# Four graph layers over one adjacency matrix: row turns as DMA transposes, and no barrier before the neighbour codes

## What was changed

Rows of layers two to four are turned by one DMA transpose a tile (`turn_sp`), issued by SyncE, straight into `hT`; layer one keeps its turns on TensorE. `h_hi` and `h_lo` become one tensor, `halves`. The adjacency slots swap places, the first four loads are issued between the stores of the weight parts, and VectorE makes the first two masks between the `low` parts of the splits. The barrier goes; single waits stand for it.

```diff
@@ project_act
-            pipeline(act, [(-1, results), (1, transposed), (4, deviation), (3, high_part)])
+            pipeline(act, [(-1, results)] + ([(1, transposed)] if l == 0 else []) + [(4, deviation), (3, high_part)])
...
+        def turned(l, t, s):
+
+            return S(f"hT{s % 2}"), 8 * (t - s % 2) + 16 + 8 * NT * (l - 1)
...
+        def turn_sp(sp, l, t):
+
+            s = t % 2
+            sp.wait_ge(S("p_lo"), NT * l + t + 1)
+            if t >= 2:
+                if l < 3:
+                    sp.wait_ge(S("p_mm"), NT * l + t - 1)
+                else:
+                    sp.wait_ge(S("f_mm"), t - 1)
+                    sp.wait_ge(S(f"h_out{s}"), parity_count(t, s) - 16)
+            sp.dma_start_transpose(out=hT[:, s], in_=halves[:, s].rearrange("p a b -> p (a b)"))\
+              .then_inc(S(f"hT{s}"), 16)
...
@@ project_pe, products
-                pe.wait_ge(S("p_hT"), b0 + t + 1)
+                if l == 0:
+                    pe.wait_ge(S("p_hT"), t + 1)
+                else:
+                    pe.wait_ge(*turned(l, t, s))
...
-            pipeline(pe, [(1, turn_pe(pe, l)), (0, products)])
+            pipeline(pe, ([(1, turn_pe(pe))] if l == 0 else []) + [(0, products)])
...
@@ aggregate_pe
-            pipeline(pe, [(0, aggregate), (-2, turn), (-3, terms)], stop=NT)
+            pipeline(pe, [(0, aggregate), (-3, terms)], stop=NT)
...
@@ sync
-            for m in (1, 2, 3):
...
+            sp.wait_ge(S("w_tr"), 2 * KT)
+            load_adj(1)
+            store_weights(1)
+            sp.wait_ge(S("w_tr"), 3 * KT)
+            load_adj(0)
+            store_weights(2)
+            turn_masks(0)
+            sp.wait_ge(S("w_tr"), 4 * KT)
+            load_adj(2)
+            store_weights(3)
+            turn_masks(1)
+            load_adj(3)
...
-            pipeline(sp, [(6, load_x1), (-1, store_own)], period=4, begin=2)
+            pipeline(sp, [(6, load_x1), (-1, store_own), (2, turn_h1)], period=4, begin=2, until=NT + 1)
...
             pipeline(sp, [(0, load_own)])
+            for t in range(NT):
+                turn_sp(sp, 2, t)
...
-                    sp.wait_ge(S("p_hT"), 3 * NT + t)
+                    sp.wait_ge(*turned(3, t - 1, t - 1))
...
+                if t < NT:
+                    turn_sp(sp, 3, t)
...
@@ vector
-            everyone(dve, 1)
...
+            make_mask(0, 0)
+            neighbour_sum(0, 0)
+            low(3, wP)
...
+            make_mask(1, 1)
+            neighbour_sum(1, 1)
+            low(4, wT[:, 1])
+            low(5, wT[:, 0])
...
-            pipeline(dve, [(3, make_mask), (1, carry_out), (3, neighbour_sum)], until=NT)
+            pipeline(dve, [(3, make_mask), (1, carry_out), (3, neighbour_sum)], begin=-1, until=NT)
...
@@ tensor
-            everyone(pe, 1)
-            pe.wait_ge(S("cst"), 5)
+            pe.wait_ge(S("wsum"), 1)
+            pe.wait_ge(S("bias1"), 1)
+            pe.wait_ge(S("cst"), 2)
```

More of the change, by code:

```diff
@@ L141, in gnn_program @@
         xn = carve(Z, 16384, [2, D], f32)
-        h_hi = carve(Z, 20480, [2, D], f16)
-        h_lo = carve(Z, 22528, [2, D], f16)
+        halves = carve(Z, 20480, [2, 2, D], f16)
         hT = carve(Z, 24576, [2, 2 * KT, P], f16)
@@ L161, in gnn_program @@
         edge = Z[:, 9600:9600 + 2112].bitcast(f8).rearrange("p (a b c d) -> p a b c d", a=3, b=HALF, d=2)
-        adj_in = [carve(Xf, 22528, [NP], i32), carve(Xf, 0, [NP], i32), carve(Xf, 11264, [NP], i32)]
+        adj_in = [carve(Xf, 11264, [NP], i32), carve(Xf, 0, [NP], i32), carve(Xf, 22528, [NP], i32)]
         h0_all = carve(Xf, 33792, [N], f32)
@@ L240, in gnn_program @@
         block = ctx.enter_context(nc.Block())
-        def everyone(eng, k):
-            eng.drain().then_inc(S("phase"), 1)
-            eng.wait_ge(S("phase"), 4 * k)
         SPLITS = [(0, 0, 0), (1, 1, 1), (2, 3, 2), (3, 4, 0), (4, 5, 0)]
@@ L335, in low_part @@
                 if inner(t, 2):
-                    dve.wait_ge(S("p_tr"), b0 + t - 1)
-                dve.scalar_tensor_tensor(h_lo[:, s, :], xn[:, s, :], 0.0, h_hi[:, s, :], ALU.max, ALU.subtract)\
+                    if l == 0:
+                        dve.wait_ge(S("p_tr"), t - 1)
+                    else:
+                        dve.wait_ge(*turned(l, t - 2, s))
+                dve.scalar_tensor_tensor(halves[:, s, 1, :], xn[:, s, :], 0.0, halves[:, s, 0, :], ALU.max, ALU.subtract)\
                     .then_inc(S("p_lo"), 1)
@@ L394, in high_part @@
                 if inner(t, 2):
-                    act.wait_ge(S("p_tr"), b0 + t - 1)
-                act.activation(h_hi[:, s, :], xn[:, s, :], ACT.Relu).then_inc(S("p_hi"), 1)
+                    if l == 0:
+                        act.wait_ge(S("p_tr"), t - 1)
+                    else:
+                        act.wait_ge(*turned(l, t - 2, s))
+                act.activation(halves[:, s, 0, :], xn[:, s, :], ACT.Relu).then_inc(S("p_hi"), 1)
             def transposed(t, s):
-                act.wait_ge(S("p_tr"), b0 + t + 1)
+                act.wait_ge(S("p_tr"), t + 1)
                 if inner(t, 2):
[L401 to L405, removed]
+                    act.wait_ge(S("p_mm"), t - 1)
                 act.activation(hT[:, s].rearrange("p a b -> p (a b)"), PS[:, s, :].bitcast(f16), ACT.Copy)\
@@ L422, in project_act, with turn_pe @@
             if l == 3:
-                pipeline(act, [(-1, deviation), (-1, high_part), (-2, transposed), (-3, terms)])
+                pipeline(act, [(-1, deviation), (-1, high_part), (-3, terms)])
                 return
-            pipeline(act, [(-1, results), (1, transposed), (4, deviation), (3, high_part)])
-        def turn_pe(pe, l):
-            b0 = NT * l
+            pipeline(act, [(-1, results)] + ([(1, transposed)] if l == 0 else []) + [(4, deviation), (3, high_part)])
+        def turn_pe(pe):
             def turn(t, s):
-                pe.wait_ge(S("p_lo"), b0 + t + 1)
+                pe.wait_ge(S("p_lo"), t + 1)
                 if inner(t, 2):
-                    pe.wait_ge(S("p_hT"), b0 + t - 1)
-                for part, h in enumerate((h_hi, h_lo)):
+                    pe.wait_ge(S("p_hT"), t - 1)
+                for part in range(2):
                     for k in range(KT):
@@ L438, in turn @@
                         ins = pe.transpose(PS[:, s, :].bitcast(f16)[:, c * P:(c + 1) * P],
-                                           h[:, s, k * P:(k + 1) * P], ident_h[:, :])
+                                           halves[:, s, part, k * P:(k + 1) * P], ident_h[:, :])
                 ins.then_inc(S("p_tr"), 1)
             return turn
+        def turn_sp(sp, l, t):
[4 more added lines that the diff above has]
+                    sp.wait_ge(S("p_mm"), NT * l + t - 1)
+                else:
+                    sp.wait_ge(S("f_mm"), t - 1)
+                    sp.wait_ge(S(f"h_out{s}"), parity_count(t, s) - 16)
+            sp.dma_start_transpose(out=hT[:, s], in_=halves[:, s].rearrange("p a b -> p (a b)"))\
+              .then_inc(S(f"hT{s}"), 16)
         def project_pe(pe, l):
@@ L534, in aggregate_pe @@
                 return
-            turn = turn_pe(pe, 3)
             def terms(t, s):
-                pe.wait_ge(S("p_hT"), 3 * NT + t + 1)
+                pe.wait_ge(*turned(3, t, s))
                 if inner(t, 2):
@@ L565, in aggregate_pe @@
             pe.wait_ge(S("fw_lo"), 1)
-            pipeline(pe, [(0, aggregate), (-2, turn), (-3, terms)], stop=NT)
+            pipeline(pe, [(0, aggregate), (-3, terms)], stop=NT)
             pe.wait_ge(S("wt"), 16 * sum(len(MATS[k]) for k in range(1, 4)))
-            turn(NT - 2, 0)
             heads(0)
@@ L572, in aggregate_pe @@
             terms(NT - 2, 0)
-            turn(NT - 1, 1)
             heads(2)
@@ L641, in turn_masks, with store_weights @@
                   .then_inc(S(f"turned{t % 3}"), 16)
-            for m in (1, 2, 3):
+            def store_weights(m):
                 sp.wait_ge(S("w_lo"), m + 1)
@@ L671, in store_own @@
                 sp.dma_start(self_rows[t], stage[:, s, :]).then_inc(S(f"own_out{s}"), 16)
-            for t in range(NT):
+            for t in range(2, NT):
                 turn_masks(t)
-                if t == 0:
-                    sp.wait_ge(S("w_out0"), 32)
-                    sp.wait_ge(S("w_out1"), 48)
+                if t == 2:
+                    load_adj(4)
                 if t + 3 < NT:
@@ L679, in _, with turn_h1 @@
                 if t == 8:
+                    sp.wait_ge(S("w_out0"), 32)
+                    sp.wait_ge(S("w_out1"), 48)
                     load_weights(1)
+            def turn_h1(t, s4):
+                turn_sp(sp, 1, t)
             sp.wait_ge(S("b_s"), NT - 2)
             sp.wait_ge(S("b_rowsum"), NT - 2)
-            pipeline(sp, [(6, load_x1), (-1, store_own)], period=4, until=-1)
+            pipeline(sp, [(6, load_x1), (-1, store_own), (2, turn_h1)], period=4, until=-1)
             sp.wait_ge(S("x_clear"), 1)
```

(38 more changed lines are left out.)

## What the kernel has to compute

```python
h = relu(layernorm(x)); x = x + relu(h @ w_self.T + (adj @ h[:, 0])[:, None] * w_neigh.sum(1))
h = relu(layernorm(x)); agg = mask @ h / deg
x = x + relu(concat([h @ W_self + b_self, agg @ W_nb + b_nb]) @ W_comb + b_comb)
h = relu(layernorm(x)); keep = A & (cumsum(A, axis=1) <= 64); m = keep @ h / cnt
x = x + leaky(h @ W_line.T + b_line) + leaky(m @ W_nb.T + b_nb)
h = relu(layernorm(x)); e = leaky(f1[:, None] + f2[None, :])      # eight heads of 64
x = x + elu(softmax(where(adj, e, -inf)) @ (h @ W))
```

## Baseline

| what | value |
|---|---|
| median of three runs | 1565.16 us |
| the profiled execution, its own time | 1563.31 us |
| its span | 1561.5 us |
| PE (TensorE matmul) busy | 1431.0 us (92%) |
| DVE (VectorE) busy | 1120.3 us (72%) |
| ACT (ScalarE) busy | 807.2 us (52%) |
| chain of waits: L529 (aggregation), L1348 (attention), L461 (products) | 27%, 27%, 18% |
| chain of waits: DMA arena<-arena, L438 (turns) | 5%, 3% |
| turns, L438: instructions | 704 |

### One profiled run, no edit

How to read it: one execution, slowest core, us unless ns; L and a number is a source line. 1 busy time by engine, 2 the same in 40 slices (tenths; PEclk the granted TensorE clock), 3 DMA queues, 4 the chain that set the end, 5 groups by cost and what they waited for, 6 DMA issues and landing times.

```text
span 1561.5 us, 33170 instructions
## 1 busy us (share of the span) xinstructions
PE 1431.0 (92%) x14006; PEld 968.9 (62%) x14006; DVE 1120.3 (72%) x1853; ACT 807.2 (52%) x732; POOL 13.5 (1%) x24
## 2 busy tenths in 40 slices
PE   3996677799999999999999999979999999999996
PEld 2543556544444444444444444537999999999996
DVE  4717777688633333588667777569999999999996
ACT  4645577733300000133201122288899999999970
POOL 0010000000000000000000000001000000000000
PEclk9999798899999999999999999999999999999998
DMA  2375999522130000000001111264230330330210
GB/s 94 103 244 193 292 315 270 127 75 94 55 115 27 27 27 27 14 0 0 27 28 54 54 52 62 75 216 152 58 94 20 76 94 9 87 94 2 57 39 19
DMA packets 137485, 135.38 MB, mean 87 GB/s; under 512 B 104988, under 2 KB 105186, under 8 KB 132236
## 3 DMA queue, kind: packets, MB, share of 16 engines
q1 hardware_dynamic: 137088, 131.68, 28.5%
q10 hardware_dynamic: 288, 2.10, 0.3%
HBM read 91.77 MB, written 34.05 MB: 81 GB/s over the span
## 4 chain that ended last, share of the span: by engine, by line
PE 84%; DVE 6%; DMA 5%; issue 2%; ACT 1%; POOL 0%; SPq 0%; DVEq 0%; ACTq 0%; POOLq 0%
PE PS L529 27%; PE PS L1348 27%; PE PS L461 18%; DMA arena<-arena 5%; PE PS L560 4%; PE PS L438 3%; DVE rows L1103 2%; PE PS L1266 2%; PE PS L1296 1%; PE PS L1311 1%; PE PS L1315 1%; DVE small L997 1%; DVE arena L1186 1%; DVE small L1181 1%; PE PS L1255 0%
## 5 line engine op out<-in xcount | busy, mean ns | idle before, releaser
L1348 PE MATMUL PS<-arena,rows 128*128 128x130 f16 x7744 | 459.7, 224 | 15.0 <-DVE rows L1103 15.0
L1348 PEld LDWEIGHTS PS<-arena,rows 128*128 128x128 fp8e5 x7744 | 458.4, 99 | 16.5 <-DVE rows L1103 16.2
L910 ACT ACTIVATE rows<-arena,small 128x2816 int8<-128x2816 f32 x176 | 448.1, 2626 | 12.6 <-DVE rows L1106 7.0
L529 PE MATMUL PS<-rows,arena 128*128 128x512 f16 x1936 | 422.9, 380 | 5.4 <-DVE rows L363 3.4
L529 PEld LDWEIGHTS PS<-rows,arena 128*128 128x128 bf16 x1936 | 188.3, 98 | 231.1 <-DVE rows L363 3.9
L461 PE MATMUL PS<-arena 128*128 128x512 f16 x1320 | 298.6, 382 | 0.7 <-ACT arena L406 0.7
L461 PEld LDWEIGHTS PS<-arena 128*128 128x128 f16 x1320 | 127.5, 99 | 144.2 <-issue 4.4
L390 ACT ACTIVATE small<-small 128x1 f32<-128x1 f32 x88 | 17.9, 203 | 328.3 <-DVE small L315 328.2
L474 DVE TENSOR_SCALAR arena<-neigh_code 128x2816 bf16 (+1 forms) x44 | 71.2, 1618 | 128.0 <-PE PS L529 128.0
L1103 DVE SCALAR_TENSOR_TENSOR rows<-rows,small,neigh_code 128x704 int32<-128x704 int32 x176 | 158.6, 938 | 3.9 <-PE PS L1348 3.7
L1106 DVE SCALAR_TENSOR_TENSOR rows<-rows,neigh_code 128x704 int32<-128x704 int32 x176 | 144.5, 880 | 1.5 <-PE PS L1348 1.5
(11 more groups left out here) (163 smaller groups left out, 1163.2 us busy)
## 6 DMA issues: line engine op xcount, KB each, us to landing
rows<-in_adj SPq DMA_DIRECT2D x21, 1354.0 KB, 7.9
arena<-f_rows SPq DMA_DIRECT2D x8, 1408.0 KB, 10.6
self_rows<-arena SPq DMA_DIRECT2D x22, 256.0 KB, 2.0
arena<-self_rows SPq DMA_DIRECT2D x22, 256.0 KB, 2.6
x_rows<-rows SPq DMA_DIRECT2D x22, 256.0 KB, 2.0
h_rows<-arena SPq DMA_DIRECT2D x22, 256.0 KB, 2.0
arena<-h_rows SPq DMA_DIRECT2D x22, 256.0 KB, 2.7
arena<-x_rows SPq DMA_DIRECT2D x8, 704.0 KB, 7.9
```

The source lines that it names most:

```text
L529: ins = pe.matmul(PS[:, 6 + s, :], blk[:, s, j, :], Y[:, j, part, :], start=j == 0 and part == 0, stop=j == NT - 1 and part == 1)
L910: act.activation(signs[:, s % SRING, :], frow[h % 2][:, :], ACT.Sign, bias=nf2[:, h, j:j + 1], scale=-1.0).then_inc(S("l_sign"), 1)
L1348: ins = pe.matmul(PS[:, b, :].rearrange("p (s c) -> p s c", s=2)[:, :, c:c + OC], near8[:, unit(h, part, j) % RING, i * P:(i + 1) * P], pi ...
```

## Expected

The prediction took TensorE to bound the time where rows are turned. Its terms, 30 + 9 + 1 - 1 = 39 us, rounded down to 38 for the weight splits' masks on VectorE, gave 1527 us, between 1513 and 1549.

## On the chip

Change in run time: -2.4%.

| | before | after |
|---|---|---|
| median | 1565.06 us (1562.25 to 1566.83, 4 runs) | 1528.35 us (1521.75 to 1531.3, 4 runs) |
| the profiled execution, its own time | 1563.31 us | 1531.3 us |
| its span | 1561.5 us | 1529.5 us |
| PE busy | 1431.0 us | 1408.1 us |
| ACT busy | 807.2 us | 751.5 us |

The ratio is 0.976, with a 95% interval of 0.9729 to 0.9791. That is 38 us less, 33 to 42 us by the interval; the two medians differ by 36.7 us. The profiled execution after is the slowest of its four, so the traces show a smaller gain, 32.0 us.

The account below looks back on a forecast made before the run.

Parts of the forecast that it names:

- The turns: Layers two to four: taking 66 turns of 0.45 us off TensorE saves 30 us, if each DMA transpose lands in time.
- The latency: New DMA transposes of 1,024 columns, in layers two to four, land in an estimated 3.5 to 4.5 us.
- The bound of 5.18 us: With double buffers, a transpose may take as long as the products of the tile between, 5.18 us, without a stall.
- the slower case: Transposes take 8.5 us with waits; layers two and three have a 6.84 us period, lose 53 us; 1599 us; slower 0.06.
- The neighbour codes: At their start, adjacency tiles loaded and masked among the weight splits bring transposes early: 9 us gained, an estimate.
- The small terms: Layer three no longer begins with a turn and its eviction, 1 us gained; layer four's last rows turn later, 1 us lost.

## Afterwards

### Why the prediction was right

The main cause of the 37 us is what the prediction named. TensorE was the limit where rows are turned and did 66 turns of 0.45 us in its own time; a DMA transpose that lands in 3.1 us does the same behind the 5.18 us of another tile's products. With the DMA turns alone the kernel took 1539.16 us instead of 1563.63 (20 to 30 us less), and the stages that had the turns became 28.2 us shorter in its trace. With the early masks and without the barrier alone, all turns staying on TensorE, it took 1557.31 us.

The change also frees ScalarE of the 66 evictions of the turned rows. That is no second cause in the products: in the kernel before, the products of all three layers waited 0.7 us for those evictions (last number: the idle time before them and what ended it):

```profile
L461 PE MATMUL PS<-arena 128*128 128x512 f16 x1320 | 298.6, 382 | 0.7 <-ACT arena L406 0.7
```

- **The turns, 30 us forecast.** In the traces before and after, the products of layer two are 8.1 us shorter, those of layer three 10.7 and the aggregation with layer four's turns 9.4, in sum 28.2 us. The period went from 5.63 to 5.18 us a tile and from 10.25 (the prediction read 10.26) to 9.80. The first turn of layer two stood in front of its products and belongs to none of these stages: from the last code to the first product it took 9.92 us before and 8.71 after. With these 1.2 us the turns gave 29.4 us.
- **The latency, estimated at 3.5 to 4.5 us.** It was scaled from the older transposes of 1,408 columns, whose best was 3.5 us. It is 3.1 us in the median and 3.9 at most. The 7.6 us median of the older ones did not carry over: in the changed kernel those still take 7.5 us, in a stage whose DMA share is 0.97 (200 to 280 us), while the new ones take 3.1. That the loads beside them make the difference is the reading; it was not tried alone.
- **The bound of 5.18 us, and the slower case.** The forecast of 1599 us was built on transposes that land too late. The rule behind it is that half of what exceeds 5.18 us is paid. It was tried with copies of the same transpose put in front of each one in layers two and three. With two copies, so three transposes a tile, a tile's products waited 6.03 us in the chain beside 5.37 us of products, the period was half of the sum, 5.70 us, and the two stages grew by 30.4 us in sum. With one copy they grew by 2.9 us. The condition of the slower case did not come true: where the kernel before moved 289 GB/s by DMA among the codes (200 to 280 us), it moved 86 GB/s in the products of layer two (326 to 336 us) and 1 GB/s in those of layer three (637 to 746 us).
- **The neighbour codes, 9 us forecast.** Too large. With the early loads, early masks and no barrier alone the kernel gained 6.6 us (3.8 to 9.4); in the traces of before and after the codes end 5.2 us earlier (300.75 against 305.95). The prediction read 16.18 us as TensorE's wait for transposes; they are two transposes behind each other, and TensorE counted the first tile between them. The first three tiles were counted 9 to 13 us earlier (154.58, 157.53 and 167.44 us against 163.66, 170.50 and 177.12), but the fourth tile's load waited for ScalarE's row sum and left only 3.0 us earlier than before. With that row sum moved forward the load left 8.8 us earlier still, and the codes ended only 0.4 us earlier: the DMA share in the changed kernel was 1.05 already from 160 to 176 us.
- **The small terms.** Layer three lost its first turn, 1.3 us of its 10.7. At the end of layer four I expected to lose 1 us; from the last aggregation to the heads it took 20.4 us instead of 21.3.
- **Not foreseen.** The heads and the attention took 538.3 us instead of 535.7, and 2.6 us were given back there. In both stretches the granted clock differs. In the heads, after a wait of 7.4 us for the rows, it was 0.82 before and 0.70 after in the first 10 us, and they took 49.7 us instead of 48.5. In the attention TensorE pauses seven times for 2.1 to 2.2 us, in both kernels. Behind four of these pauses the clock fell for a while after the change (0.83 in each of the 10 us from 1121, 1181, 1301 and 1421 us), behind three before it (0.91 in the 20 us from 1266 and from 1386 us, 0.83 in the 10 us from 1456 us), and the attention took 488.6 us instead of 487.1. Seven kernels were traced. Four of them have four such falls, a clock of 0.70 to 0.72 at the start of the heads, and 538.2 to 538.3 us for the whole stretch; three have three falls, 0.81 to 0.87, and 535.1 to 535.8 us. The four are those whose products in layers two and three run with hardly a pause, the three those where turns or late transposes break them up. What decides behind which pauses the clock falls was not tried and stays open.

The sum of the traces is 5.2 + 29.4 - 2.6 = 32.0 us; the medians differ by 36.7 us, and the four executions after scatter from 1521.75 to 1531.3 us, the traced one being the slowest. So 1527 us against 1528.35 is also luck by a few us: the turns were forecast about right, the codes 4 us too high, and 2.6 us of loss were missing.

The Trainium skill, in "VectorE: DVE Perf Modes", section "Rules for kernel authors", says to transpose 128x128 on TensorE if PSUM will do as the target, and to use the DMA otherwise; the table in its section "The three transpose paths" gives 390 ns on TensorE and 1309 ns by DMA for one such block of bf16. This case goes the other way: eight blocks took 0.45 us of TensorE and 3.1 us by DMA, and the slower path won, because TensorE was full in the products of layer three before, while the DMA engines stood at 0.00 of their time (637 to 746 us).

### What to carry to other kernels

Where one engine is full, compare a moved operation not by its own duration but by whether it lands within the time that double buffers hide; here that was the 5.18 us of the neighbouring tile's products, and with two buffers half of the excess was paid. A second copy of the suspected transfer, then a third, shows on the chip how far away that edge is. Work pulled ahead of a stage that is full of DMA traffic gave back part of its head start here: the first three tiles came 9 to 13 us earlier, the last code 5.2 us. Size such a gain by the idle DMA time that it fills, not by the wait that disappears.

### What the runs showed of the hardware

- A DMA transpose of 128 x 1,024 float16 within the on-chip memory landed in 3.0 to 3.9 us in the changed kernel (3.0 to 4.3 with the turns alone), and SyncE was busy 1.23 us in the median to issue it. Plain stores of the same 256 KB to `x_rows` and `h_rows` landed in 2.0 us. Those to `self_rows`, in layer two among the new transposes, landed in 3.1 us; with the turns on TensorE they took 2.0 us, so the transposes are not free for the transfers beside them.
- Transposes issued one behind another overlap: in the chain with three, each further one added 1.3 to 1.4 us, about its issue, not its 3.1 us.
- In the stage of the neighbour codes, where all DMA together moved 276 GB/s (200 to 280 us), the transposes of 1,408 columns took 3.5 to 11.9 us, and issuing one took up to 5.5 us.
- The end of the neighbour codes scatters between executions. With the old front it was 305.95 us before and 310.19 us with the DMA turns alone, which change nothing up to there. With the changed front it was 299.20, 299.77, 300.36 (one row sum earlier) and 300.75 us, and 292.00 us on another chip. A difference of a few us at that point of a single trace proves nothing.
